# A decoder layer on one core: first self scores in front of the ok sum, one read of the ok row, and the normalised rows turned just before the cross query projection

## The edit

Three things change. On TensorE, a step's first self scores are issued ahead of the ok sum of an older group, and no longer behind it. On VectorE, only the least of the four counts is read (the copy of the four counts is dropped); when it is under 128, the exact search runs for all four rows of the group, where it ran before only for those rows whose own count was under 128. The transposes of the normalised rows, and the copies of them on ScalarE, move within the step from ahead of the key projections to just ahead of the cross query projection.

```diff
                 old, weigh = self_group(p, 3), self_group(p, 4)
+                self_scores(p, 0)
                 if old is not None:
                     pe.wait_ge(ok_ready, old + 1)
                     after(pe, os_ready, (old - 1) // 2)
                     nc.tensor.matmul(ok_ps, ones_col[:], row_ok[:], start=True, stop=True).then_inc(ok_summed, 1)
-                self_scores(p, 0)
                 turn_cross(p, 2 * c - 1)
...
-                    after(pe, ok_read, 2 * upto(p - 2, NG))
+                    after(pe, ok_read, upto(p - 2, NG))
...
-                b = turning(p)
-                if b is not None:
-
-                    pe.wait_ge(x1_ready, NT * (b + 1))
-                    for h in range(2):
-                        after(pe, turned_s[h], upto(2 * (p - 3) + 1, 2 * NG))
-                        after(pe, turned_x[h], upto(2 * c + 1, 2 * NG))
-                    for q in range(DC):
-                        for i in range(NT):
-                            last = nc.tensor.transpose(pt[q][:, i * P:(i + 1) * P], x1[:, i, q * P:(q + 1) * P], ident[:])
-                    last.then_inc(nt_ready, 1)
-                    pe.wait_ge(nt_copied, DC * (b + 1))
                 if m is not None:
...
                     project_v(ws_pair, x_T[:, 0], x_T[:, 1], P).then_inc(vs_proj, 1)
+                b = turning(p)
+                if b is not None:
+
+                    pe.wait_ge(x1_ready, NT * (b + 1))
+                    for h in range(2):
+                        after(pe, turned_s[h], upto(2 * (p - 3) + 2, 2 * NG))
+                        after(pe, turned_x[h], upto(2 * c + 1, 2 * NG))
+                    for q in range(DC):
+                        for i in range(NT):
+                            last = nc.tensor.transpose(pt[q][:, i * P:(i + 1) * P], x1[:, i, q * P:(q + 1) * P], ident[:])
+                    last.then_inc(nt_ready, 1)
+                    pe.wait_ge(nt_copied, DC * (b + 1))
                 if k is not None:
...
-                b = turning(p)
-                if b is not None:
-
-                    act.wait_ge(nt_ready, b + 1)
-                    after(act, qx_proj, PAIRS * b)
-                    for q in range(DC):
-                        nc.scalar.copy(x1_T[:, q, :], pt[q][:]).then_inc(nt_copied, 1)
...
                     copy_turned_self(old, 3)
+                b = turning(p)
+                if b is not None:
+
+                    act.wait_ge(nt_ready, b + 1)
+                    after(act, qx_proj, PAIRS * b)
+                    for q in range(DC):
+                        nc.scalar.copy(x1_T[:, q, :], pt[q][:]).then_inc(nt_copied, 1)
                 if k is not None:
...
             def read_ok(g):
 
                 dve.wait_ge(ok_summed, g + 1)
-                nc.vector.tensor_copy(rows_ok[0:1, 0:GT], ok_ps).then_inc(ok_read, 1)
-                nc.vector.tensor_reduce(rows_ok[0:1, GT:GT + 1], ok_ps, AX.X, ALU.min).then_inc(ok_read, 1)
+                nc.vector.tensor_reduce(rows_ok[0:1, 0:1], ok_ps, AX.X, ALU.min).then_inc(ok_read, 1)
 
             def check(g):
 
                 dve.wait_ge(found_ready, g + 1)
-                alone(dve, ok_read, 2 * g + 2)
-                least = dve.value_load(rows_ok[0:1, GT:GT + 1], min_val=0, max_val=P)
+                alone(dve, ok_read, g + 1)
+                least = dve.value_load(rows_ok[0:1, 0:1], min_val=0, max_val=P)
                 with dve.If(least < P):
                     for i in range(GT):
-                        rows = dve.value_load(rows_ok[0:1, i:i + 1], min_val=0, max_val=P)
-                        with dve.If(rows < P):
-                            exact_search(g % RING, i)
+                        exact_search(g % RING, i)
```

## The program it belongs to

```python
def reference(x, ctx, ...):
    # self attention: each row keeps only its 51 largest scores, values pass through relu
    dots = jnp.einsum('bhid,bhjd->bhij', q, k) * 256 ** -0.5
    topk_vals, _ = jax.lax.top_k(dots, 51)
    dots = jnp.where(dots >= topk_vals[..., -1:], dots, mask_value)
    out = jnp.einsum('bhij,bhjd->bhid', softmax(dots), relu(v))
    x = _layernorm(x + out @ W_out.T + b_out)
    # cross attention: queries from x, keys and values from ctx, full softmax
    x = _layernorm(x + cross(x, ctx))
    # mixture of experts: softmax of 8 logits, best 2 of them weighted, silu(gate) * up, down
    return _layernorm(x + experts(x))
```

## Where the time went without the edit

| | before |
|---|---|
| median of 3 runs | 2024.08 us (2017.26 to 2024.52) |
| profiled execution, its own time | 2024.24 us |
| its span | 2022.5 us |
| busy: PE (TensorE matmul) | 1558.4 us, 77% |
| busy: DVE (VectorE) | 1472.2 us, 73% |
| busy: ACT (ScalarE) | 1508.3 us, 75% |
| busy: POOL (GpSimd) | 309.0 us, 15% |
| 30 to 490 us (self alone): PE, DVE, ACT busy; granted clock | 277.36, 384.24, 369.83 us; 0.74 |
| 490 to 1490 us (self and cross) | 842.01, 852.05, 884.14 us; 0.94 |
| 1490 to 1535 us (last self groups) | 21.54, 33.85, 18.02 us; 0.72 |
| 1535 to 2022 us (cross alone, experts) | 405.58, 198.09, 230.80 us; 0.92 |

### Profiler output for the unedited kernel

One profiled execution on the slowest core, in us unless ns is written; L12 is line 12 of the kernel. 1 busy time (PEld: TensorE's weight loads), 2 busy tenths in 40 slices (PEclk: granted clock), 3 DMA queues, 4 the chain that ended last, 5 costly groups with the idle time before them and its releaser, 6 DMA issues.

```text
span 2022.5 us, 36161 instructions
## 1 busy us (share of the span) xinstructions
PE 1558.4 (77%) x9826; PEld 1057.7 (52%) x9826; DVE 1472.2 (73%) x3704; ACT 1508.3 (75%) x3759; POOL 309.0 (15%) x1060
## 2 busy tenths in 40 slices
PE   4556565666888888878888888798768888888991
PEld 2334343444555555645555555465445656656891
DVE  3888988888898888869889988788875323453525
ACT  5787888787899988879889988888865343554671
POOL 0111111111111111111111111111110000031106
PEclk8677777787899989979989999899878988999996
DMA  3000000000000000000010000000000015211334
GB/s 107 10 14 12 10 20 15 12 9 22 22 18 28 20 17 17 25 25 17 18 38 20 20 17 25 25 18 15 20 9 12 22 38 202 89 52 46 102 100 128
DMA packets 58276, 72.44 MB, mean 36 GB/s; under 512 B 6288, under 2 KB 51088, under 8 KB 57744
## 3 DMA queue, kind: packets, MB, share of 16 engines
q1 hardware_dynamic: 54928, 61.11, 9.6%
q0 software_dynamic: 3072, 8.39, 1.3%
HBM read 50.47 MB, written 19.01 MB: 34 GB/s over the span
## 4 chain that ended last, share of the span: by engine, by line
PE 33%; issue 28%; DVE 22%; ACT 11%; POOL 3%; DVEq 2%; DMA 1%; SPq 0%; POOLq 0%; ACTq 0%
PE sc L585 5%; PE bank_a L576 5%; PE bank_b L763 5%; PE pt L591 4%; DVE next L1096 3%; DVE ps_sb L1134 3%; PE ox_ps L599 3%; DVE below L1085 3%; DVE neg_max L1143 3%; PE os_ps L599 3%; ACT side_unused L872 2%; PE sc L840 2%; ACT s_sb L864 2%; ACT side L876 2%; POOL y_pick L548 2%
## 5 line engine op out<-in xcount | busy, mean ns | idle before, releaser
L872 ACT ACTIVATE side_unused<-s_sb,neg_cut 128x512 bf16<-128x512 f32 x512 | 366.0, 736 | 0.0
L1134 DVE SCALAR_TENSOR_TENSOR ps_sb<-s_sb,found,ps_sb 128x512 f32<-128x512 f32 x256 | 181.5, 745 | 117.5 <-issue 91.4
L1143 DVE TENSOR_REDUCE neg_max<-sc 128x1 f32<-128x512 f32 x256 | 163.9, 682 | 138.2 <-PE sc L585 137.9
L895 ACT ACTIVATE px_sb<-sc,neg_max 128x512 f32<-128x512 f32 x256 | 174.5, 692 | 103.4 <-DVE neg_max L1143 102.8
L591 PE MATMUL pt<-ident,ps_sb 128*128 128x128 f32 x1024 | 156.7, 298 | 120.8 <-DVE ps_sb L1134 64.6
L864 ACT ACTIVATE s_sb<-sc 128x512 f32<-128x512 f32 x256 | 151.6, 605 | 120.7 <-PE sc L585 120.3
L591 PEld LDWEIGHTS pt<-ident,ps_sb 128*128 128x128 f32 x1024 | 120.3, 150 | 174.6 <-issue 91.2
L876 ACT ACTIVATE side<-s_sb,neg_cut 128x512 bf16<-128x512 f32 x256 | 184.6, 734 | 18.6 <-POOL neg_cut L454 18.5
L907 ACT COPY px_T<-pt 128x512 f32<-128x512 f32 x256 | 140.4, 604 | 62.6 <-PE pt L591 60.4
L591 PE MATMUL pt<-ident,px_sb 128*128 128x128 f32 x1024 | 153.8, 294 | 28.5 <-ACT px_sb L895 23.1
L885 ACT ACTIVATE ps_sb<-s_sb,neg_top 128x512 f32<-128x512 f32 x256 | 172.8, 736 | 0.0
(11 more groups left out here) (224 smaller groups left out, 3239.3 us busy)
## 6 DMA issues: line engine op xcount, KB each, us to landing
ws_pair<-w_self SPq DMA_DIRECT2D x96, 128.0 KB, 2.0
wx_pair<-w_cross SPq DMA_DIRECT2D x96, 128.0 KB, 2.0
x_pages<-blank SPq DMA_DIRECT2D x3, 1664.0 KB, 14.3
x_page<-x_pages SPq DMA_DIRECT2D x39, 128.0 KB, 2.1
y_rows<-y_page SPq DMA_DIRECT2D x39, 128.0 KB, 1.7
w_gu<-w_gate_up SPq DMA_DIRECT2D x8, 512.0 KB, 5.0
x_T<-xT SPq DMA_DIRECT2D x4, 512.0 KB, 3.9
x_res<-x SPq DMA_DIRECT2D x4, 512.0 KB, 4.0
```

The costliest lines, as they stand in the source:

```text
L872: ins = nc.scalar.activation(side_unused[:, i, :], s_sb[:, j, i, :], ACT.Sign, bias=neg_cut[:, j, c, i:i + 1], scale=1.0, accum_out=sides[ ...
L895: nc.scalar.activation(px_sb[:, k, :], sc[h][:], ACT.Exp, bias=neg_max[:, k:k + 1], scale=1.0, accum_out=sumx[:, pair % 2, at:at + 1]).the ...
L1134: nc.vector.scalar_tensor_tensor(out=ps_sb[:, i, :], in0=s_sb[:, g % RING, i, :], scalar=found[:, g % RING, 1, i:i + 1], in1=ps_sb[:, i, : ...
L1143: nc.vector.tensor_reduce(neg_max[:, k:k + 1], sc[h][:], AX.X, ALU.max, negate=True).then_inc(max_ready, 1)
```

## Expected

VectorE was taken to set the pace while there is self work. Terms 28 + 12 + 4 - 6 - 4 = 34 us, taken as 26, gave 2050 us, range 2020 to 2068.

## Timing with the edit

New time over old: 1.0143, so slower.

| | before | after |
|---|---|---|
| median | 2022.88 us (2017.26 to 2024.52, 4 runs) | 2051.34 us (2049.45 to 2053.29, 4 runs) |
| ratio | | 1.0143, 95% interval 1.0123 to 1.0164 |
| profiled execution, its span | 2024.24, 2022.5 us | 2053.29, 2051.5 us |
| PE, DVE, ACT busy | 1558.4, 1472.2, 1508.3 us | 1557.4, 1495.4, 1509.4 us |

The changed kernel is 1.43% slower (1.23 to 1.64), 28.9 us by the ratio. Only VectorE has more work, by 23.2 us.

A forecast was written before the change was run, and what follows sets the result against it.

The forecast's parts named there:

- an allowance: Whole kernel: the sum of 34 us was lowered to 26 because ScalarE runs further ahead in odd steps.
- The price of three more searches: One late group on VectorE: three more exact searches, 31 us less some 3 us of register loads, charged 28 us in full.
- the register load alone: Stretch with self work alone: most of VectorE's idle time was put down to the register load behind the ok row.
- The ok sum behind the scores: Even self-stage steps: the ok row comes 1.15 us later and VectorE waits for it; twelve steps cost about 12 us.
- The 4 us for later steps: Some steps after the self stage: the later ok row costs perhaps 4 us more.
- the 8 us taken off because ScalarE runs further ahead: Odd steps: ScalarE running further ahead was the reason to take 26 us instead of the summed 34.
- The dropped copy: Reading of the ok row on VectorE: 0.10 us saved in each of 64 groups, 6 us off.
- The turning: Moved transposes and copies: removes a 6.6 us stall over three steps, but the query projection still waits; 4 us off.
- The way in which the kernel was to be faster after all: Self stage: scores up to 7.9 us earlier regain half of TensorE's 66 us wait, giving 2015 us; faster 0.10.

## Looking back

### Why the prediction was right in its total, with several terms off and one missing

The time came to 2051.34 us where 2050 was forecast. The main cause of the measured loss is the one named: the exact search for all four rows of the one group (number 62 of 0 to 63) whose count falls under 128. The step of that group takes 63.58 us where it took 34.97, 28.6 us more, on VectorE, which was on the chain. The issue order on TensorE adds about 11 us alone and 16 together with the late turning, and a gain that the forecast had not seen, from VectorE's program loading its code at other places, takes about as much away. That the total came out within 2 us is luck: three terms were off, an allowance was empty, and the missing gain made up for most of it.

- The price of three more searches, charged at 28 us in full: right on the spot, where it measured 28.6 us. VectorE's masks and maxima gate both streams there, and nothing hid it: a stretch of cross-only work over 100 us later still began 33.3 us late. As the price of the edit it was wrong. With the row guards taken out of the old kernel and nothing else changed, the time rose 15.6 us (12.1 to 19.0), and with guards and both reads put back into the new one it fell 15.1 us. The step that failed is the omission of what the edit does to the program where it isn't carried out: the old kernel stalled some 2.3 us behind the ok row in 12 of 64 groups, each time with a packet of instructions loaded in the gap. The forecast had read VectorE's idle time there as the register load alone; from 30 to 490 us, six stalls make up about 13.6 of its 43.1 us. With the guards taken out and nothing else changed, as many groups stall, but mostly other ones, and there it cost less: 19.8 us were gained at nine old places and 10.2 us lost at nine new ones. So that kernel came to the threshold of group 62, ahead of its first search, 10.1 us sooner.
- That cause is shown by what the branch holds: with the search left out, no group stalls and the threshold of group 62 comes 34.9 us sooner, 27.6 us of it gained at the groups that stalled; with 19 small writes put behind the four searches, 38 groups stall and it comes 29.4 us later, at 2079.29 us in all. What decides which groups stall, and which stalls cost their full length, was not found; filling the program up again did not bring the old pattern back.
- The ok sum behind the scores, charged at 12 us in the steps with self work alone: right (twelve steps at its 1.15 us would be 13.8). With this order alone, VectorE waited 12.3 us longer there for the ok row, and the kernel took 10.9 us more (7.7 to 14.3). The 4 us for later steps was not there, and the 8 us taken off because ScalarE runs further ahead wasn't either. TensorE's wait for `row_ok` did fall by 28 us in the changed kernel, and no gain from it is to be seen.
- The dropped copy, put at 6 us: too much. In unstalled groups the time from the first read to the mask fell from 1.53 to 1.47 us on average, which is under 4 us for 64 groups if all of it counts. No kernel was run with this edit alone.
- The turning, put at 4 us off: missed. Alone it gave 0.8 us less, with an interval from 2.6 us less to 1.2 us more. VectorE's wait ahead of the cross maxima fell from 21.0 to 5.6 us, and its wait ahead of the low part of the cross queries rose from 18.2 to 31.8 us: the query projection still needs the same rows, and now gets them at the end of the step. On top of the new order it costs: there the first wait fell by 6.8 us only and the second rose by 15.3, and the kernel with both is 7.1 us later at group 62 than the one with the order alone.
- The sum, read from the times at which VectorE writes the groups' thresholds: with the new order and the late turning, but guards and both reads put back, the kernel came to group 62 16.6 us behind the old one. The changed kernel gets there 11.2 us sooner than that, by code loaded at other places and up to 4 us of the copy (this split was not measured). The search then adds 28.6 us, and a granted clock of TensorE that happened to be higher than in the old kernel's trace (0.97 and 0.88 in the same stretch) takes off 5 us behind it: 29.0 us by the two traces, 28.9 by the ratio.
- The way in which the kernel was to be faster after all, that earlier scores loosen the stretch with self work alone, did not happen: it is about 12 us longer by that edit. Its sum was off as well: 33 us gained against 28 lost make 2019 us from 2024, not the stated 2015.

### What to carry to other kernels

Look for rare branches in the trace before simplifying what guards them: one group in 64 took the search here, and searching four rows instead of one cost 28.6 us, while a guard that passes a row over costs about a microsecond (as far as the gaps show: 3.00 us between the one search and the mask before, with three such guards in between, and 0.15 us without them). Price a skipped block too: where an engine jumps over unrolled code in every step, look for gaps behind the branch that hold a packet of the instruction queue, and try a version with an empty block to see what it costs (here 49 us in all, of which 11.7 us were the search itself and 27.6 us the groups that had stalled). Don't count the gaps alone: two kernels with 12 of them each came to the search 10.1 us apart. And measure edits together too, as two that cost 11 and nothing alone cost 16 together. A wait of an engine that doesn't set the pace is no gain to be had; ask first whether what is put in its place delays the engine that does.

### What the runs showed of the hardware

A branch on VectorE over code that isn't carried out took 1.3 us in most groups from the read of the register's source to the next instruction, and mostly 3.5 to 4 us in the others (12 of 64 groups before, 8 in the changed kernel, 12 with all rows searched, 38 with 19 more small writes in the branch, none with the block nearly empty). Every one of the long gaps held a packet of the instruction queue; of the 52 short ones before, 6 did. By the times of the thresholds such a stall cost between nothing and 2.7 us. TensorE's granted clock in the same stretch of cross-only work was 0.88 in one execution, 0.97 in another and 1.00 in a third (the first two are means of 1.2 and 2.4 GHz); the stretch took 58.0, 53.3 and 51.7 us.
